# Unsplit float32 operands in place of three-pass float32r products, and attention scores in row tiles, in a two-layer graph kernel

### Which function is being tuned?

```python
# layer 0, per graph
query, keyt, value = x @ Wq_w.T + Wq_b, x @ Wk_w.T + Wk_b, x @ Wv_w.T + Wv_b
weight = adj * exp(query @ keyt.T)
weight = weight / sum(weight, axis=2, keepdims=True)
x1 = layernorm(x + weight @ value)
# layer 1, per graph
q, k, v = heads(x1 @ Wq.T + bq), heads(x1 @ Wk.T + bk), heads(x1 @ Wv.T + bv)   # 8 heads of 32
attn = softmax(q @ k.T * 32 ** -0.5 * (adj + adj))
out = layernorm(x1 + concat(attn @ v) @ Wo.T + bo)
```

### Which lines change?

Each three-pass product becomes one product of unsplit float32 operands, four matmuls instead of twelve. The remainders and the engines' work for them go, and so do the stacking transfers. Each copy out of PSUM is made by one engine: x1T and g move to VectorE, the others stay on ScalarE. The scores of two heads are computed together from 32-row operands, each head in its own row tile of TensorE and its own PSUM bank; the pair waits for the masks of the pair before. Five weights are given to the kernel transposed, and are not transposed on the chip. The order of the stages on the engines is rewritten.

```diff
 TENSOR_ORDER = """
-transpose:0
-scores:0 v1
-scores:1 transpose:1 g
-scores:2 x1T transpose:2 attend_last r
-scores:3 q
-scores:4 transpose:3 s0
-scores:5 k transpose:4 v0 transpose:5
-scores:6 y p0T
-scores:7 transpose:6 transpose:7 xT attend_first a0
+transpose:0 scores:0 v1 transpose:1 g
+scores:1 x1T transpose:2 attend_last r transpose:3 q
+scores:2 s0 transpose:4 k transpose:5 v0
+scores:3 y p0T transpose:6 xT transpose:7 attend_first a0
 """
 VECTOR_ORDER = """
 copy:0
-mask:0 stats0 rsum
-mask:1 norm0 v1 g x1T
-mask:2 rows copy:1
-mask:3 q oT copy:2 copy:3
-mask:4 p0m copy:4 k
-mask:5 copy:5 v0 copy:6
-mask:6 h1 p0T stats1
-mask:7 copy:7 xT h0
+mask:0 stats0 mask:1 rsum
+norm0 copy:1 g v1 x1T rows
+mask:2 mask:3 copy:2 oT copy:3
+mask:4 mask:5 p0m copy:4 copy:5
+mask:6 mask:7 h1 stats1 copy:6 copy:7 h0
 """
...
-            def three_passes(dst, lhs, rhs, lhs_cols, rhs_cols=slice(0, D)):
-
-                terms = [(lhs[a][:, k, lhs_cols], rhs[b][:, k, rhs_cols]) for k in range(C) for a, b in ((0, 0), (0, 1), (1, 0))]
-                for n, (left, right) in enumerate(terms):
-                    mm = nc.tensor.matmul(dst, left, right, start=(n == 0), stop=(n == len(terms) - 1))
+            def product(dst, lhs, rhs, lhs_cols):
+
+                for k in range(C):
+                    mm = nc.tensor.matmul(dst, lhs[:, k, lhs_cols], rhs[:, k, :], start=(k == 0), stop=(k == C - 1))
                 return mm
...
-                def scores(s):
-                    if s == 0:
-                        wait_setup(pe, t, "out_bias")
-                    if s % 2 == 0:
-                        pe.wait_ge(stacked[t.parity][s // 2], t.count_of_parity(4 * 16))
-
-                    before, hb = (t, s - 2) if s >= 2 else (t + (-1), s + HEADS - 2)
+                def scores(pair):
+
+
+                    if pair == 0:
+                        once(pe, t, out_bias_made, 1)
+                        pe.wait_ge(q_done, t.count(C))
+                        pe.wait_ge(k_done, t.count(C))
+                    before, hb = (t, 2 * pair - 1) if pair else (t + (-1), HEADS - 1)
                     if before.started:
                         pe.wait_ge(masked_done, before.count(HEADS * C, (hb + 1) * C))
                     for c in range(C):
-                        mm = nc.tensor.matmul(score_ps[s % 2][:, c, :], stacks[t.parity][:, 0, s, c * P:(c + 1) * P],
-                                              stacks[t.parity][:, 1, s, :], start=True, stop=True)
-                    mm.then_inc(score_full, 1)
+                        for h in (2 * pair, 2 * pair + 1):
+                            group, r = divmod(h, PER_GROUP)
+                            rows = slice(HD * r, HD * r + HD)
+                            mm = nc.tensor.matmul(score_ps[h % 2][:, c, :], qT_sb[t.parity][rows, group, c * P:(c + 1) * P],
+                                                  kT_sb[t.parity][rows, group, :], start=True, stop=True, tile_position=(HD * r, 0))
+                            if c == C - 1:
+                                mm.then_inc(score_full, 1)
...
-                def mid_x1T():
-                    act.wait_ge(x1T_full, mid.count())
-                    nc.scalar.copy(x1T_hi[:], x1T_ps[:]).then_inc(x1T_hi_done, 1)
...
                 def mid_x1T():
-                    dve.wait_ge(x1T_hi_done, mid.count())
-                    lo_part(x1T_lo[:], x1T_ps[:], x1T_hi[:]).then_inc(x1T_lo_done, 1)
+                    dve.wait_ge(x1T_full, mid.count())
+                    if t.started:
+                        dve.wait_ge(v1_full, t.count())
+                    nc.vector.tensor_copy(x1T_sb[:], x1T_ps[:]).then_inc(x1T_done, 1)
```

More of the change, by code:

```diff
@@ L30 @@
 F32 = mybir.dt.float32
-F32R = mybir.dt.float32r
 ALU = mybir.AluOpType
@@ L54 @@
 TENSOR_ORDER = """
-transpose:0
-scores:0 v1
-scores:1 transpose:1 g
-scores:2 x1T transpose:2 attend_last r
-scores:3 q
-scores:4 transpose:3 s0
-scores:5 k transpose:4 v0 transpose:5
-scores:6 y p0T
-scores:7 transpose:6 transpose:7 xT attend_first a0
+transpose:0 scores:0 v1 transpose:1 g
+scores:1 x1T transpose:2 attend_last r transpose:3 q
+scores:2 s0 transpose:4 k transpose:5 v0
+scores:3 y p0T transpose:6 xT transpose:7 attend_first a0
 """
 SCALAR_ORDER = """
-copy:0
-exp:0 g copy:1 x1T
+copy:0 exp:0 copy:1
 exp:1
[L69 to L74, removed]
+exp:2 copy:2 r q exp:3 copy:3 p0
+exp:4 k copy:4 v0
+exp:5 copy:5 p0T xT
+exp:6 copy:6 exp:7 copy:7
 """
@@ L88 @@
 neg:0 rstd0
[L89 to L92, removed]
+neg:1 rsum_wide x_plus
+neg:2 neg:3 x1_plus
+neg:4
 neg:5
@@ L96 @@
 """
-SETUP = ("m0", "biases", "wv0", "wq1", "wk1", "wv1", "wo1", "out_bias")
-SPLIT = tuple(name for name in SETUP if name not in ("biases", "out_bias"))
 TENSOR_FILL = {
     -3: "xT setup:m0 setup:biases",
-    -2: "g setup:wv0 s0 v0 setup:wq1 p0T xT a0",
-    -1: "g setup:wk1 x1T setup:wv1 setup:wo1 q s0 k v0 setup:out_bias p0T xT a0",
+    -2: "g s0 v0 p0T xT a0",
+    -1: "g x1T q s0 k v0 setup:out_bias p0T xT a0",
 }
 SCALAR_FILL = {
-    -3: "xT setup:m0",
-    -2: "g setup:wv0 p0 v0 p0T setup:wq1 xT",
-    -1: "g setup:wk1 x1T setup:wv1 q setup:wo1 p0 k v0 p0T xT",
+    -3: "setup:m0 xT",
+    -2: "p0 v0 p0T xT",
+    -1: "q p0 k v0 p0T xT",
 }
 VECTOR_FILL = {
-    -3: "xT setup:m0 setup:biases",
-    -2: "g setup:wv0 rows p0m v0 p0T setup:wq1 xT h0",
-    -1: "stats0 norm0 g setup:wk1 x1T rows setup:wv1 q setup:wo1 p0m k v0 p0T setup:out_bias xT h0",
+    -3: "setup:biases",
+    -2: "g rows p0m h0",
+    -1: "stats0 norm0 g x1T rows p0m setup:out_bias h0",
 }
+TRANSPOSED = ("L0_gnn_Wv_w", "L1_gnn_Wq", "L1_gnn_Wk", "L1_gnn_Wv", "L1_gnn_Wo")
 class Graph:
@@ L164, in sem @@
             return ctx.enter_context(nc.semaphore(name))
[L167 to L171, removed]
+        by_chunks = lambda w: w.rearrange("(c p) d -> p c d", p=P)
+        wq0_sb, wk0_sb = sb("wq0_sb", [C, D]), sb("wk0_sb", [C, D])
+        m0_sb = sb("m0_sb", [C, D])
+        wv0T, wq1T, wk1T, wv1T, wo1T = (sb(n, [C, D]) for n in ("wv0T", "wq1T", "wk1T", "wv1T", "wo1T"))
         ident = sb("ident", [P])
@@ L193, in build @@
         sum0, rsum0 = sb("sum0", [C]), sb("rsum0", [C])
-        p0T_hi, p0T_lo = sb("p0T_hi", [C, N], F32R), sb("p0T_lo", [C, N], F32R)
+        p0T_sb = sb("p0T_sb", [C, N])
         h0 = sb("h0", [C, D])
         x1 = [sb(f"x1_{i}", [C, D]) for i in range(2)]
[L198 to L202, removed]
+        x1T_sb = sb("x1T_sb", [C, N])
+        qT_sb = [sb(f"qT{i}", [GROUPS, N]) for i in range(2)]
+        kT_sb = [sb(f"kT{i}", [GROUPS, N]) for i in range(2)]
         v1_sb = [sb(f"v1_{i}", [C, D]) for i in range(2)]
@@ L247, in build @@
         ident_zero, consts_made = sem("ident_zero"), sem("consts_made")
-        setup_ps_full, setup_hi, setup_copied = sem("setup_ps_full"), sem("setup_hi"), sem("setup_copied")
+        m0_full, biases_full, out_bias_full = (sem(n + "_full") for n in ("m0", "biases", "out_bias"))
+        m0_copied, biases_copied, out_bias_made = sem("m0_copied"), sem("biases_copied"), sem("out_bias_made")
         xT_full, g_full, v0_full, s0_full, p0T_full, a0_full = (sem(n + "_full") for n in ("xT", "g", "v0", "s0", "p0T", "a0"))
@@ L252, in build @@
         score_full, pT_full, oT_full, r_full, y_full = (sem(n + "_full") for n in ("score", "pT", "oT", "r", "y"))
[L254 to L257, removed]
+        xT_done, g_done, v0_done = (sem(n + "_done") for n in ("xT", "g", "v0"))
+        row_dot_done, row_bias_done, p0_done, p0m_done, rsum0_done, p0T_done, h0_done = (
+            sem(n + "_done") for n in ("row_dot", "row_bias", "p0", "p0m", "rsum0", "p0T", "h0"))
         x_plus_done, x1_done, x1_plus_done = sem("x_plus_done"), sem("x1_done"), sem("x1_plus_done")
-        x1T_hi_done, x1T_lo_done, q_hi_done, q_lo_done, k_hi_done, k_lo_done, v1_done = (
-            sem(n + "_done") for n in ("x1T_hi", "x1T_lo", "q_hi", "q_lo", "k_hi", "k_lo", "v1"))
+        x1T_done, q_done, k_done, v1_done = (sem(n + "_done") for n in ("x1T", "q", "k", "v1"))
         masked_done, neg_max_done, probs_done = sem("masked_done"), sem("neg_max_done"), sem("probs_done")
@@ L263, in build @@
         rsum_wide_done = sem("rsum_wide_done")
-        rsum_done, r_done, oT_done, oT_hi_done, oT_lo_done, h1_done = (
-            sem(n + "_done") for n in ("rsum", "r", "oT", "oT_hi", "oT_lo", "h1"))
+        rsum_done, r_done, oT_done, h1_done = (sem(n + "_done") for n in ("rsum", "r", "oT", "h1"))
         stats_done, mean_var_done, var_eps_done, rstd_done = (
@@ L285, in build, with once @@
         block = ctx.enter_context(nc.Block())
-        setup_ps = {"m0": work[0], "biases": work[2], "wv0": score_ps[0], "wq1": score_ps[1], "wk1": pT_ps[0], "wv1": pT_ps[1],
-                    "wo1": oT_ps, "out_bias": score_ps[0]}
+        m0_ps, biases_ps, out_bias_ps = work[0], work[2], score_ps[0]
         def order_of(t, steady, fill={}):
             return (fill.get(t.offset, steady) if t.peeled else steady).split()
```

(130 more changed lines are left out.)

107 lines of the change are left out of this document (31 added, 76 removed).

### Where does the old version spend its time?

One profiled execution on the slowest core, in us unless ns is written; L12 is line 12 of the kernel. 1 busy time (PEld: TensorE's weight loads), 2 busy tenths in 40 slices (PEclk: granted clock), 3 DMA queues, 4 the chain that ended last, 5 costly groups with the idle time before them and its releaser, 6 DMA issues.

```text
span 753.6 us, 22516 instructions
## 1 busy us (share of the span) xinstructions
PE 703.3 (93%) x6192; PEld 635.2 (84%) x6192; DVE 645.7 (86%) x2289; ACT 563.9 (75%) x1677; POOL 318.5 (42%) x711
## 2 busy tenths in 40 slices
PE   6789999999999999999999999999999999999783
PEld 6778898888889988888898888889888888988661
DVE  1788989999998999999899999989999999999761
ACT  2457888777778887777878777788878778788672
POOL 1123533454454345545434454543445454344433
PEclk9999999999999999999999999999999999999997
DMA  5166555546665454666555456655545665554440
GB/s 167 43 155 155 130 136 142 138 130 162 167 156 127 129 138 130 155 167 163 129 126 138 130 149 167 167 127 132 138 130 141 167 167 131 133 139 100 122 117 29
DMA packets 79445, 103.06 MB, mean 137 GB/s; under 512 B 11840, under 2 KB 46656, under 8 KB 79424
## 3 DMA queue, kind: packets, MB, share of 16 engines
q1 hardware_dynamic: 78608, 102.28, 53.7%
q10 hardware_dynamic: 816, 0.53, 0.2%
HBM read 27.27 MB, written 8.39 MB: 47 GB/s over the span
## 4 chain that ended last, share of the span: by engine, by line
PE 42%; DVE 17%; ACT 13%; issue 13%; POOL 11%; DMA 1%; SPq 1%; POOLq 1%; DVEq 1%; ACTq 0%
PE work L491 20%; PE pT_ps L500 7%; ACT probs L725 5%; POOL rstd L411 5%; PE oT_ps L570 4%; DVE masked L853 4%; DVE x L974 4%; PE work L500 4%; PE score_ps L587 3%; POOL out L423 3%; PE work L646 3%; ACT pT L732 2%; ACT parts L769 1%; ACT p L779 1%; DVE p0T_lo L834 1%
## 5 line engine op out<-in xcount | busy, mean ns | idle before, releaser
L725 ACT ACTIVATE probs<-masked,neg_max 128x256 f32<-128x256 f32 x512 | 257.2, 509 | 81.8 <-POOL neg_max L431 61.6
L431 POOL TENSOR_SCALAR neg_max<-row_max 128x2 f32<-128x2 f32 x256 | 56.1, 219 | 369.5 <-DVE row_max L853 362.2
L853 DVE CUSTOM_DVE_ANT_0 masked<-score_ps,adj_heads 128x256 f32<-128x256 f32 x512 | 195.2, 419 | 10.1 <-PE score_ps L587 6.1
L500 PE MATMUL pT_ps<-ident,probs 128*128 128x128 f32 x1024 | 149.6, 273 | 1.8 <-ACT probs L725 1.0
L500 PEld LDWEIGHTS pT_ps<-ident,probs 128*128 128x128 f32 x1024 | 116.8, 140 | 4.9 <-issue 1.2
L587 PE MATMUL score_ps<-stacks 128*128 128x256 f32 x512 | 113.6, 304 | 2.8 <-DMA stacks<-parts 2.7
L732 ACT COPY pT<-pT_ps 128x512 f32<-128x512 f32 x192 | 114.2, 595 | 2.6 <-PE pT_ps L500 2.5
L725 ACT ACTIVATION_READ_ACCUMULATOR probs<-masked,neg_max 128x1 f32 x512 | 100.0, 195 | 0.0
L587 PEld LDWEIGHTS score_ps<-stacks 128*128 128x128 f32 x512 | 78.4, 191 | 3.7 <-DMA stacks<-parts 2.5
L500 PE MATMUL work<-ident,x 128*128 128x128 f32 x256 | 47.6, 289 | 27.4 <-DVE x L974 22.0
L570 PE MATMUL oT_ps<-pT,v 128*32 128x256 f32 x1024 | 69.2, 388 | 0.7 <-ACT pT L732 0.7
(11 more groups left out here) (130 smaller groups left out, 2215.1 us busy)
## 6 DMA issues: line engine op xcount, KB each, us to landing
stacks<-parts SPq DMA_DIRECT2D x512, 128.0 KB, 2.3
x<-in_x SPq DMA_DIRECT2D x32, 256.0 KB, 2.8
adj_front<-in_adj SPq DMA_DIRECT2D x32, 256.0 KB, 3.0
adj_heads<-in_adj SPq DMA_DIRECT2D x32, 256.0 KB, 3.4
out_x<-out SPq DMA_DIRECT2D x32, 256.0 KB, 2.3
wk_sb<-in_L_gnn_Wk_w ACTq DMA_DIRECT2D x1, 256.0 KB, 4.0
wq_sb<-in_L_gnn_Wq_w SPq DMA_DIRECT2D x1, 256.0 KB, 4.3
wv_sb<-in_L_gnn_Wv_w ACTq DMA_DIRECT2D x1, 256.0 KB, 5.1
```

Of the source, the lines that this page charges most:

```text
L431: nc.gpsimd.tensor_scalar(neg_max[:, h, :], row_max[:, h, :], -SCALE, 0.0, ALU.mult, ALU.add).then_inc(neg_max_done, 1)
L500: mm = nc.tensor.transpose(dst[:, a, c * P:(c + 1) * P], src[:, c, a * P:(a + 1) * P], ident[:])
L725: nc.scalar.activation(probs[h % RING][:, c, :], masked[h % RING][:, c, :], ACT.Exp, bias=neg_max[:, h, c:c + 1], scale=SCALE, accum_out=r ...
L853: nc.vector.tensor_tensor_reduce(masked[h % RING][:, c, :], score_ps[h % 2][:, c, :], adj_heads[g.parity][:, c, :], 1.0, LOWEST, ALU.mult, ...
```

### How fast was the old version?

| | before |
|---|---|
| median of 3 runs | 752.31 us (751.63 to 753.09) |
| span of the profiled execution | 753.6 us |
| mean granted TensorE clock | 0.989 |
| TensorE matmul busy | 703.3 us (93%), 6192 instructions |
| TensorE weight loads busy | 635.2 us (84%) |
| VectorE busy | 645.7 us (86%), 2289 instructions |
| ScalarE busy | 563.9 us (75%), 1677 instructions |
| GpSimd busy | 318.5 us (42%), 711 instructions |
| stacking DMAs | 512 of 128 KB, 2.3 us to landing |

### What happened to the run time?

The edit cost 17.2% of the run time.

The kernel became slower: 881.49 us against 752.52 us, a ratio of 1.172 (95% interval 1.168 to 1.177), 129 us more. The time lies within the range that was given, near its upper end, 37 us above the time named as likeliest. TensorE set the pace before, apart from about 0.6 us per step in which it waited; now it is busy for the whole of a steady step, and VectorE, ScalarE and GpSimd do less than before.

A forecast was written before the change was run, and what follows sets the result against it. TensorE was taken to bound the kernel: 21.33 + 2.1 (products) + 1.5 (scores) + 0.3 (mask waits) gives 25.2 us per graph, 3.0 more. So 752 + 95 - 3 = 844 us, 8 in 10 between 812 and 890.

The forecast's parts named there:

- A float32 product costs more than three float32r passes: TensorE products: four float32 matmuls take 1.72 us against 1.42, 0.30 more; seven products add 2.1 us per graph.
- Row tiles overlap: Scores on TensorE: 16 float32 matmuls take 3.4 us per graph, not 6.9; without overlap, about 950 us in all.
- the price of entering and leaving the row tiles: Scores on TensorE: 0.4 us per graph, within the 1.5 us more that the scores were to cost.
- The base step: One steady step before the change: 22.24 us for one graph, with TensorE busy for 21.33 us.
- waits for masks: TensorE, as scores come in pairs: some 0.3 us of waits per graph, making 25.2 us per graph.
- multiplied by 32 graphs: Whole kernel: 3.0 us more per graph over 32 graphs is 95 us.
- The 3 us saved in setup: Setup: it loses its transposes and splits, about 3 us less.
- Work taken off the other engines buys nothing beyond TensorE's idle time: VectorE, ScalarE, GpSimd and DMA queues: none sets the step; freed work is worth at most 0.91 us per graph.
- The rival side: TensorE: float32 matmul at 0.33 us or less, scores no dearer, idle time gone: about 725 us; faster given 0.06.

### Why the prediction held, and where its sum was off

**The main cause.** The kernel is bound by TensorE, and the change gives TensorE 5.1 us more work per graph: 26.40 us of matmul time in each steady step against 21.27, with the step going from 21.88 to 26.40 us. Putting the products back to three float32r passes took 74 us off, putting the scores back to full-array float32r took 91 us off, and both took the kernel from 881.5 to 740.5 us, 12 us below before. So both parts are causes, and the rest of the change costs nothing on balance: the new stage order, the paired waits and the lighter other engines together gain 0.1 us per step, and the drain of the pipeline becomes some 10 us shorter. Hidden in that balance, TensorE waits about 0.3 us per step for masks once its own work is light again. By the order in which they are put back, the scores are 2.2 to 3.05 us of a step and the products 1.6 to 2.4 us.

**A float32 product costs more than three float32r passes: right.** The prediction added 2.1 us per graph for seven products. A float32 matmul of 256 columns runs as two instructions of 0.215 us, so four matmuls take 1.72 us; twelve float32r matmuls took 1.42 us. The count was off: there are eight products per graph (g, s0, v0, a0, q, k, v1, y), not seven, so that by the same rates the term is 2.4 us and not 2.1. With the float32 products alone in the kernel before, a step grew by 2.0 us and the time to 815.8 us.

**Row tiles overlap: right.** The prediction expected two heads side by side in the time of one. The pair took 1.06 us, of which 0.86 are matmuls: four of its eight instructions, run alone between products, took 0.63 us, so the other four add 0.43. With the same float32 scores over all 128 rows, without tiles, a pair took 1.73 us and the kernel 945.8 us, so the tiles are worth 64 us, 1.92 us per step.

**The step that failed: the price of entering and leaving the row tiles.** The prediction gave 0.4 us for it per graph, once. It is 0.4 us for each of the four score pairs, some 1.6 us: product, pair and product take 4.72 us where their matmuls are 4.30 us, and without tiles the excess is gone. With each pair run in two halves, a product or transposes between them, the tiles are entered eight times per step, and each added entry cost some 0.35 us more where nothing waited (the kernel took 996.4 us, with new waits and a lower clock in parts of it). That term alone, 1.2 us per graph, is 34 us over 28.5 steps (the 129 us of loss, divided by 4.52 us per step), nearly the whole of the 37 us missed. It hides in the profile, as half of it is charged to the neighbours: a product beside a pair takes 1.83 us instead of 1.72. At each pair the weight loads stand idle for 0.29 us without a recorded wait, and without tiles they do not. The Trainium skill says in TensorEngine Tiling (Array Packing), Key Properties, that changing the tiling mode drains the TensorE. The trace agrees as far as it can show it, with those idle weight loads and 0.39 to 0.42 us for going in and out once. The same section of the Trainium skill says that different tiles can execute in parallel, and the trace agrees there as well, with 0.43 us for each further four instructions in two tiles.

**Smaller errors that cancelled, by luck.** The products were one short, 0.3 us per step too little. The base step was read from one long step (22.24 us), while the mean is 21.88, another 0.36 us too little growth. Against these, 0.3 us per step of waits for masks did not come, since TensorE never idles in the steady steps; and the growth was multiplied by 32 graphs where it came 28.5 times, 10 us too much. The 3 us saved in setup did not come either: the first score starts at 43.89 us against 44.25 before. Together these come to only the 3 us that the price of the tiles leaves open.

**Work taken off the other engines buys nothing beyond TensorE's idle time: right for the steady steps.** VectorE lost 3.4 us per step, ScalarE 1.6, and the 512 stacking transfers went, for at most the 0.61 us per step in which TensorE had idled. Where the pipeline drains it is worth more: with products and scores both put back, the last steps are some 10 us shorter than before.

**The rival side.** The prediction's case for a faster kernel needed a float32 matmul at 0.33 us or less; it is 0.43 us in every long run.

The two parts are worth 0.85 us less per step together than alone. In the trace of the kernel with both put back, this is mostly waiting that comes back when TensorE is lighter: about 0.3 us for masks and 0.4 us for x1. No run takes these waits away, so the sizes are read and not tested. Left open is what makes the granted clock drop in some steps when each score pair runs in two halves.

### What carries over to other kernels?

Where TensorE is the limit, count instructions times their start-to-start distance before giving up a split: here four float32 matmuls lose to twelve float32r ones by 0.3 us per product, and relief on VectorE, ScalarE and the DMA queues does not pay for it. Price row tiles with about 0.4 us for every group that goes in and out of the tile shape, not once per loop (no run isolated the same price for column tiles), and put as much tiled work as possible into one group. Read a step's length from a mean over many steps, and look for the cost of a change of shape in the groups beside it.

### What did the runs show of the hardware?

- A change of tile shape is paid in both neighbours: beside a pair of row tiles of 0.86 us of matmuls stand 0.2 us inside its own span and 0.1 us in each product next to it. The weight loads stand idle for 0.29 us before each pair.
- Four float32 matmuls of 256 columns cost 1.73 us in the full array and 0.86 us in two row tiles of 32 rows, beside the price of the change. A matmul of 32 rows without a neighbour in another tile was not run, so that the gain comes from the tiles side by side, and not from fewer rows, is a reading.
- The clock can fall behind short waits: with each score pair run in two halves, waits of 0.59 and 0.23 us within 2 us were followed by about 3 us at 1.2 GHz, in which an attention call took 1.87 us instead of 1.00 us. It fell in 14 of 27 steps, with like waits in all of them.
